# Output projection of window attention as three split passes, placed later in the turn, and image statistics in swapped turns

**Profiler page.** One profiled execution on the slowest core, in us unless ns is written; L12 is line 12 of the kernel. 1 busy time (PEld: TensorE's weight loads), 2 busy tenths in 40 slices (PEclk: granted clock), 3 DMA queues, 4 the chain that ended last, 5 costly groups with the idle time before them and its releaser, 6 DMA issues.

```text
span 2587.4 us, 111806 instructions
## 1 busy us (share of the span) xinstructions
PE 2443.7 (94%) x45884; PEld 2110.6 (82%) x45884; DVE 2154.8 (83%) x4424; ACT 2136.7 (83%) x3757; POOL 1833.4 (71%) x1826
## 2 busy tenths in 40 slices
PE   3999789989998999899899999999999999999999
PEld 2777567766776777798799999999999999999998
DVE  5899789978997888667788888888888888888885
ACT  2778678767776787566599999999999999999998
POOL 2555455545555555566488888888888888888888
PEclk9999999999999999999899999999999999999999
DMA  4222122212221111344201111111111111100000
GB/s 148 80 83 81 46 94 78 78 61 94 78 78 47 58 50 51 106 131 123 85 29 43 37 38 43 40 43 37 38 44 40 43 37 38 43 26 22 21 18 25
DMA packets 55800, 152.28 MB, mean 59 GB/s; under 512 B 6608, under 2 KB 20944, under 8 KB 55632
## 3 DMA queue, kind: packets, MB, share of 16 engines
q1 hardware_dynamic: 55632, 149.93, 17.7%
HBM read 98.52 MB, written 51.38 MB: 58 GB/s over the span
## 4 chain that ended last, share of the span: by engine, by line
PE 84%; ACT 6%; DVE 6%; issue 3%; POOL 0%; DMA 0%; SPq 0%; DVEq 0%; POOLq 0%; ACTq 0%
PE bank L1321 11%; PE bank L1323 10%; PE bank L1322 10%; PE quad_banks L1321 8%; PE quad_banks L1322 8%; PE quad_banks L1323 8%; PE bank L1389 5%; PE quad_banks L1378 4%; PE bank L1404 3%; PE quad_banks L1482 3%; PE bank L1340 3%; PE bank L1482 3%; ACT prob L682 2%; PE bank L1310 2%; DVE vx L990 2%
## 5 line engine op out<-in xcount | busy, mean ns | idle before, releaser
L618 POOL TENSOR_TENSOR hl<-hf,hh 128x448 fp32r<-128x448 f32 x896 | 1025.8, 1158 | 168.2 <-ACT hf L817 154.9
L1197 DVE SCALAR_TENSOR_TENSOR bank<-oring,dw,bank 128x448 f32<-128x448 f32 x896 | 615.0, 686 | 20.0
L816 ACT ACTIVATE hh<-quad_banks,fc1i 128x448 fp32r<-128x448 f32 x896 | 582.4, 650 | 54.7 <-PE quad_banks L1323 46.0
L817 ACT ACTIVATE hf<-quad_banks,fc1i 128x448 f32<-128x448 f32 x896 | 583.7, 652 | 0.0
L1321 PE MATMUL quad_banks<-t1h,w_hi 128*128 128x448 f32 x896 | 328.5, 367 | 5.6 <-DVE t1l L1216 5.6
L1322 PE MATMUL quad_banks<-t1h,w_lo 128*128 128x448 f32 x896 | 328.1, 366 | 0.0
L1323 PE MATMUL bank<-hl,w_hi 128*128 128x448 f32 x896 | 327.9, 366 | 0.0
L1323 PE MATMUL quad_banks<-t1l,w_hi 128*128 128x448 f32 x896 | 327.6, 366 | 0.0
L1322 PE MATMUL bank<-hh,w_lo 128*128 128x448 f32 x896 | 327.4, 365 | 0.0
L1321 PE MATMUL bank<-hh,w_hi 128*128 128x448 f32 x896 | 327.1, 365 | 0.0
L529 POOL TENSOR_TENSOR xn_lo<-xn,xn_hi 128x512 fp32r<-128x512 f32 x112 | 128.1, 1144 | 191.9 <-ACT xn_hi L660 191.9
(11 more groups left out here) (195 smaller groups left out, 6064.5 us busy)
## 6 DMA issues: line engine op xcount, KB each, us to landing
ximg<-x SPq DMA_DIRECT2D x112, 448.0 KB, 3.4
ximg<-x_in SPq DMA_DIRECT2D x56, 448.0 KB, 3.4
x<-ximg SPq DMA_DIRECT2D x56, 448.0 KB, 2.5
y_out<-yb SPq DMA_DIRECT2D x112, 224.0 KB, 2.0
xs<-x_in SPq DMA_DIRECT2D x42, 448.0 KB, 3.4
wm<-wm_in SPq DMA_DIRECT2D x1, 512.0 KB, 5.4
w1f<-w_in SPq DMA_DIRECT2D x1, 512.0 KB, 8.7
w<-w_in SPq DMA_DIRECT2D x1, 512.0 KB, 9.6
```

Source lines behind the costliest of these rows:

```text
L618: g.tensor_tensor(hl[:, k, :], hf[:, k, :], hh[:, k, :].bitcast(F32), ALU.subtract).then_inc(hl_ready, 1)
L816: a.activation(hh[:, j, :], p, ACT.Gelu, bias=bias)
L817: a.activation(hf[:, j, :], p, ACT.Gelu, bias=bias).then_inc(hf_ready, 1)
L1197: m = d.scalar_tensor_tensor(acc, src, dw[:, k:k + 1], acc, ALU.mult, ALU.add)
```

**Starting point.**

- median of 3 runs: 2585.65 us (2583.84 to 2588.34)
- the profiled execution, own time / span: 2589.18 us / 2587.4 us
- PE (TensorE matmul) busy: 2443.7 us (94%)
- DVE (VectorE) busy: 2154.8 us (83%)
- ACT (ScalarE) busy: 2136.7 us (83%)
- POOL (GpSimd) busy: 1833.4 us (71%)
- stretch 400 to 700 us, busy of 300: PE 278.71, DVE 264.48, ACT 225.25, POOL 163.37

**Reference program.**

```python
def attention_block(x, ln_gamma, ln_beta, w_qkv, b_qkv, w_out, b_out):   # 8x8 windows, 8 heads of 16
    ...
    xn = (win - mu) * rsqrt(var + 1e-5) * ln_gamma + ln_beta
    q, k, v = split(xn @ w_qkv.T + b_qkv)
    attn = softmax(einsum('nhqd,nhkd->nhqk', q * scale, k))
    o = einsum('nhqk,nhkd->nhqd', attn, v)
    o = o.transpose(0, 2, 1, 3).reshape(-1, T, C)
    o = o @ w_out.T + b_out                      # the projection that the change touches
    ...
# x: (4, 128, 112, 112) float32; gn: group norm, 32 groups
x = x + attention_block(gn(x), ...)
x = x + linear_attention_and_mlp_block(gn(x), ...)   # needs the statistics of the new x
return x
```

**Patch.** The output projection was one fp32 matmul of `wout` with `ot` into bank 4, between the two halves of the attention matmuls. It becomes three matmuls of rounded (float32r) high and low parts: high by high, low weight by high, high weight by low. It goes into bank 7 and stands after the transposed scores and ahead of the values. ScalarE writes `ot` twice, once rounded; GpSimd subtracts for the low part (`ot_low`); the copy of the result (`ob_evac`) comes after the exponentials and the residual at the end of GpSimd's turn. On VectorE the statistics of a finished strip move from the turn with `gg` 1 to the one with `gg` 0, one strip further back, and those of the next image the other way. `kv`, of the second stage, is laid over other memory. GpSimd's two casts and `ln_rstd` keep their order; the memory of `kv` and the weight parts `wos` are set up once.

```diff
--- before.py
+++ after.py
@@ -55,6 +55,7 @@
 FC1_BANKS = 3
 FC2_LAG = 4
 CTX_LAG = 2
+KV_BASE = 12 * 1024
 XQ = 4
 X0_FLIGHT = 7
 X0_AHEAD = 4
@@ -104,6 +105,7 @@
         kvb = sb("kvb", [P, NIMG, 2 * P])
         qb = sb("qb", [P, NIMG])
         wvs = sb("wvs", [P, 2, P // 2])
+        wos = [sb(f"wo_{n}", [P, P], F32R) for n in ("hi", "lo")]
         pws = [sb(f"pw_{n}", [P, 2, P], F32R) for n in ("hi", "lo")]
         ctxs = [sb(f"ctx_{n}", [P, NIMG, P], F32R) for n in ("hi", "lo")]
         ident16 = sb("ident16", [P, P], BF16)
@@ -138,6 +140,11 @@
             k = PAR.index(name)
             return par[:, k:k + 1]
 
+
+        stack_k = ExitStack()
+        sb("kv_below", [P, KV_BASE], F32, stack_k)
+        kv = sb("kv", [P, 2, 4, 2, 2, P], F32, stack_k)
+        stack_k.close()
 
         stack_b = ExitStack()
         xs = sb("xs", [P, STRIP], F32, stack_b)
@@ -161,6 +168,7 @@
         rden = sb("rden", [P, 2, 4, 8], F32, stack_b)
         oh = sb("oh", [P, 2, 512], F32, stack_b)
         ot = sb("ot", [P, 2, 512], F32, stack_b)
+        ots = [sb(f"ot_{n}", [P, 2, 512], F32R, stack_b) for n in ("hi", "lo")]
         ob = sb("ob", [P, 2, 512], F32, stack_b)
 
         stack_s = ExitStack()
@@ -171,7 +179,6 @@
 
         tsth = sb("tsth", [P, 2, STRIP], F32R, stack_b)
         tstl = sb("tstl", [P, 2, STRIP], F32R, stack_b)
-        kv = sb("kv", [P, 2, 4, 2, 2, P], F32, stack_b)
         stack_b.close()
 
         oring = sb("oring", [P, RING, QW])
@@ -250,6 +257,7 @@
         oh_ready = [sem(f"oh_ready{n}") for n in range(2)]
         ot_mm = sem("ot_mm")
         ot_ready = sem("ot_ready")
+        otl_ready = sem("otl_ready")
         out_mm = sem("out_mm")
         ob_ready = sem("ob_ready")
         x1_ready = sem("x1_ready")
@@ -322,7 +330,8 @@
                     step((i * STRIPS + s) * 2 + gg, i, s, gg, near)
             for i in range(NIMG):
                 strip(i, 0)
-                with eng.Fori(1, GN_STRIP) as s:
+                strip(i, 1)
+                with eng.Fori(2, GN_STRIP) as s:
                     strip(i, s)
                 strip(i, GN_STRIP)
                 strip(i, GN_STRIP + 1)
@@ -550,6 +559,13 @@
                 cast_q(0, 0)
                 cast_k(0, 0)
 
+            def ot_low(G, gg):
+                n = P * GROUP_PAIRS[gg]
+                pool.wait_ge(ot_ready, G + 1)
+                hold(pool)
+                g.tensor_tensor(ots[1][:, gg, 0:n], ot[:, gg, 0:n],
+                                ots[0][:, gg, 0:n].bitcast(F32), ALU.subtract).then_inc(otl_ready, 1)
+
             def residual(G, s, gg):
                 pool.wait_ge(ob_ready, G + 1)
                 hold(pool)
@@ -560,20 +576,21 @@
                 ng = 1 - gg
                 if near(1):
                     xn_low(G + 1, ng)
-                if gg == 0 and near(2):
-                    ln_rstd(G + 2, gg)
                 if near(-2):
-                    residual(G - 2, strip_back(i, s)[1], gg)
-                if gg == 1 and near(2):
+                    ot_low(G - 2, gg)
+                if near(2):
                     ln_rstd(G + 2, gg)
                 if near(1):
                     cast_q(G + 1, ng)
                     cast_k(G + 1, ng)
                 if at_norms(i, s) and gg == 0:
                     gn_coef(i + 1, norms_at(i))
+                if near(-2):
+                    residual(G - 2, strip_back(i, s)[1], gg)
 
             def epilogue():
                 for gg in range(2):
+                    ot_low(NG - 2 + gg, gg)
                     residual(NG - 2 + gg, STRIPS - 1, gg)
 
             gn_coef(0, ((0, 0),))
@@ -629,7 +646,8 @@
         def _(act):
             a = nc.scalar
             act.wait_ge(consts_loaded, 16 * NCONST)
-            a.activation(pws[0][:], wm[:, 0:2, :], ACT.Copy).then_inc(weights_hi, 1)
+            a.activation(pws[0][:], wm[:, 0:2, :], ACT.Copy)
+            a.activation(wos[0][:], wmat("wout"), ACT.Copy).then_inc(weights_hi, 1)
             act.wait_ge(par_ready, 1)
 
             def late_high():
@@ -687,12 +705,14 @@
 
                 n = P * GROUP_PAIRS[gg]
                 act.wait_ge(ot_mm, G + 1)
-                a.activation(ot[:, gg, 0:n], bank[4][:, 0:n], ACT.Identity, bias=v("bv")).then_inc(ot_ready, 1)
+                a.activation(ots[0][:, gg, 0:n], bank[4][:, 0:n], ACT.Identity, bias=v("bv"))
+                a.activation(ot[:, gg, 0:n], bank[4][:, 0:n], ACT.Identity, bias=v("bv"))\
+                    .then_inc(ot_ready, 1)
 
             def ob_evac(G, gg):
                 n = P * GROUP_PAIRS[gg]
                 act.wait_ge(out_mm, G + 1)
-                a.activation(ob[:, gg, 0:n], bank[4][:, 0:n], ACT.Identity, bias=v("bout"))\
+                a.activation(ob[:, gg, 0:n], bank[7][:, 0:n], ACT.Identity, bias=v("bout"))\
                     .then_inc(ob_ready, 1)
 
             def prologue():
@@ -709,7 +729,6 @@
                 ng = 1 - gg
                 if near(-2):
                     ot_evac(G - 2, gg)
-                    ob_evac(G - 2, gg)
                 if near(3):
                     if at_norms(i, s) and gg == 1:
                         act.wait_ge(gcoef_ready, i + 2)
@@ -718,6 +737,8 @@
                     q_evac(G + 1, ng)
                     k_evac(G + 1, ng)
                 exps(G, gg)
+                if near(-2):
+                    ob_evac(G - 2, gg)
                 if near(2):
                     xn_evac(G + 2, gg)
                 if i == 0 and at_norms(i, s) and gg == 0:
@@ -898,6 +919,7 @@
             dve.wait_ge(weights_hi, 1)
             d.tensor_copy(wvs[:].rearrange("p e (j d) -> p e j d", j=QUADS),
                           wmat("wv").rearrange("p (j e d) -> p e j d", j=QUADS, e=2))
+            d.tensor_tensor(wos[1][:], wmat("wout"), wos[0][:].bitcast(F32), ALU.subtract)
             d.tensor_tensor(pws[1][:], wm[:, 0:2, :], pws[0][:].bitcast(F32), ALU.subtract).then_inc(weights_lo, 1)
             for k, name in enumerate(("s1", "s2")):
                 d.tensor_scalar(obc[:, k, :], cmat("ident"), par_(name), None, ALU.mult)
@@ -1079,9 +1101,9 @@
                     ln_moments(G + 2, gg)
                 if near(-1):
                     normalise(G - 1, ng, 0)
-                if gg == 1 and near(-2):
-                    strip_stats(*strip_back(i, s), G - 1)
-                if i + 1 < NIMG and gg == 0 and not (isinstance(s, int) and (s == 0 or s >= GN_STRIP)):
+                if gg == 0 and near(-4):
+                    strip_stats(*strip_back(*strip_back(i, s)), G - 2)
+                if i + 1 < NIMG and gg == 1 and not (isinstance(s, int) and (s == 0 or s >= GN_STRIP)):
                     next_stats(i, s + 2)
                 if near(2):
                     ln_norm(G + 2, gg)
@@ -1097,6 +1119,7 @@
             def epilogue():
                 normalise(NG - 1, 1, 1)
                 normalise(NG - 1, 1, 0)
+                strip_stats(NIMG - 1, STRIPS - 2, NG - 2)
 
             for s in range(X0_AHEAD, STRIPS):
                 m = x0_stats(s)
@@ -1400,8 +1423,8 @@
 
             def out_project(G, gg):
                 n = P * GROUP_PAIRS[gg]
-                pe.wait_ge(ot_ready, G + 1)
-                mm(bank[4][:, 0:n], wmat("wout"), ot[:, gg, 0:n], start=True, stop=True).then_inc(out_mm, 1)
+                pe.wait_ge(otl_ready, G + 1)
+                split_mm(bank[7][:, 0:n], [w[:] for w in wos], [x[:, gg, 0:n] for x in ots]).then_inc(out_mm, 1)
 
             def prologue():
                 ln_transpose(0, 0)
@@ -1426,12 +1449,12 @@
                     score_rows(G, gg, near(-1))
                 if near(-1):
                     pe.wait_ge(v_ready, G)
+                    if near(-3):
+                        pe.wait_ge(ob_ready, G - 2)
                     attend(G - 1, ng, 1)
                 if near(2):
                     pe.wait_ge(xn_ready, G + 2)
                     ln_transpose(G + 2, gg)
-                if near(-2):
-                    out_project(G - 2, gg)
                 if near(-1):
                     attend(G - 1, ng, 0)
                 if norms:
@@ -1444,9 +1467,15 @@
                         pe.wait_ge(oh_ready[1], G)
                     project_q(G + 1, ng)
                     if near(-2):
-                        pe.wait_ge(ob_ready, G - 1)
+                        pe.wait_ge(ot_ready, G - 1)
                     project_k(G + 1, ng)
                 score_cols(G, gg)
+                if near(-2):
+                    if near(1):
+                        pe.wait_ge(q_ready, G + 2)
+                    else:
+                        pe.wait_ge(oh_ready[1], G)
+                    out_project(G - 2, gg)
                 if near(-1):
                     pe.wait_ge(oh_ready[0], G)
                 project_v(G, gg)
@@ -1454,15 +1483,17 @@
                     ln_back(G + 2, gg)
 
             def epilogue():
-                pe.wait_ge(ob_ready, NG - 2)
                 out_transpose(NG - 2, 0)
```

(7 more changed lines are left out.)

**Predicted.** One loop of waits through TensorE and VectorE was taken to set each attention turn. Delays ahead of the values less gained margins lose 0.36 us a pair, 20 us over 56 pairs: 2585.65 + 20 = 2605 us, range 2582 to 2622.

**Outcome.** New time over old: 1.0279, so slower.

| | before | after |
|---|---|---|
| median of 4 runs | 2585.19 us (2583.84 to 2588.34) | 2657.97 us (2655.82 to 2662.17) |
| ratio to before | | 1.0279, 95% interval 1.0266 to 1.0291 |
| span of the profiled execution | 2587.4 us | 2656.3 us |
| start of the last exponential | 1057.8 us | 1120.4 us |
| one pair of turns in the steady part (starts of exponentials) | 8.39 + 8.46 = 16.85 us | 8.81 + 9.06 = 17.87 us |

The change is slower by 72.8 us. Of the 68.9 us between the two spans, 62.1 lie between the first and the last exponential of the attention stage, 6.4 behind the last one and 0.5 ahead of the first; the later stages run alike (GpSimd's 896 subtractions for the MLP take 1158 ns each before and 1160 ns after).

The account below looks back on a forecast made before the run.

Parts of the forecast that it names:

- That VectorE's part would end last after the change: Window-attention loop: with the output projection out of TensorE's part, VectorE's copy, maxima and normalised half end last, limiting the gain.
- The margins that would be gained, 0.33 and 0.43 us: Next query projection: TensorE began it 0.33 and 0.43 us after VectorE's half was ready; only these are gained.
- The cost ahead of the values, 0.54 and 0.69 us: Three passes ahead of the values delay VectorE's part in full: 0.69 us for four pairs, estimated 0.54 for three.
- The 0.1 us taken off because the maxima had waited for the row scores: Turn with 0.54 us delay: its loss of about 0.2 us is cut by 0.1, maxima having waited for row scores.
- Added work on ScalarE and GpSimd fits into idle time: ScalarE's added copy and GpSimd's added subtraction were claimed to fit into idle time; no cost was counted.
- Moving the statistics keeps VectorE's sum: Moving strip statistics between turns was claimed to leave VectorE's summed work unchanged; no cost was counted.
- The strongest way to the other side, TensorE's total work alone sets the turn: Attention turns: three pairs save 0.22 us, four an estimated 0.3, some 30 us in all, hence 2556 us; faster 0.2.

**Why the direction was right and the size far too small.**

**The cause.** The output projection was moved from a place where it ran beside VectorE's maxima and normalisation to one where everything waits for it: ahead of the values. From the start of the exponentials to the end of the copy of the values took 1.98 and 2.48 us before (the two kinds of turn) and takes 2.71 and 3.37 us after, 0.73 and 0.89 us more. Those are the lengths of the projection on the chain of waits (0.37 + 0.18 + 0.17 and 0.43 + 0.23 + 0.23 us). From the copied values to the end of the first pass of the next query projection it gave back 0.31 us (3.63 to 3.32) and 0.29 us (3.32 to 3.03), since VectorE's maxima and normalised half end last there. The net, 0.42 and 0.60 us, is what the turns grew by (8.39 to 8.81 and 8.46 to 9.06), 1.02 us a pair, some 57 us over 56 pairs. With one fp32 matmul in the new place and none of the added operations the kernel took 2664.9 us; with that matmul back in the old place, and the added operations kept, 2601.6 us. The difference of 63 us is the place. It was shown from the other side too: halving the row maxima took 59 us off the kernel after, and left the steady turns before as they were.

**Which steps failed.** The forecast was a loss of 20 us, 0.36 us a pair; the profiled executions differ by 68.9 us and a pair by 1.02 us. Three terms account for it: the cost ahead of the values was sized 0.39 us a pair too low (22 us in all), the time from the end of VectorE's work to the start of the matmul that waits for it was put at nothing, where it is 0.14 us twice a pair (16 us), and the edges of the images and both ends of the stage had no term (12 us). The mechanism and the direction were right.

**That VectorE's part would end last after the change.** Right. TensorE waited for the normalised half 27 times in the stretch from 700 to 1,000 us, where before it did once.

**The margins that would be gained, 0.33 and 0.43 us.** Each was read as the distance from the end of VectorE's multiplication to the start of the query projection. That is the gain only if the matmul could start at once when VectorE ends last, and it starts 0.14 us later, in both kinds of turn. So 0.43 became 0.29, and 0.33 would have become 0.19 but for the next point. The first pass itself adds nothing to the miss: from its start to its end it took 0.42 and 0.47 us before and 0.41 and 0.47 us after. The Trainium skill, "TensorE: Matmul & The Clock Gate", section "Single matmul latency", gives a warm bf16 matmul alone (398 + N) / 2.4 ns, which is an estimated 166 ns above its N columns. The trace agrees that a pass alone takes longer than its spacing in a row: for these rounded passes 0.47 against 0.23 us at 512 columns.

**The cost ahead of the values, 0.54 and 0.69 us.** Mis-sized, and the largest miss: it measured 0.73 and 0.89 us. Three passes were counted at their spacing in a row, but the first stands behind 32-row score matmuls and took 0.37 or 0.43 us. With two of the passes left out the pair became shorter by 0.82 us, exactly their spacing, so the second and third were sized well and the first was not.

**The 0.1 us taken off because the maxima had waited for the row scores.** Right. Before, the values of this kind of turn were copied by 704.74 us, and the maxima began 0.15 us later, just behind the row scores (L1358):

```profile
704.36 0.43 PE L1358 MATMUL quad_banks<-k,q 32*64 32x128 bf16 x32 [0.31 <-ACT prob L682]
...
704.89 2.29 DVE L997 TENSOR_REDUCE mx<-quad_banks 128x32 bf16<-128x2048 f32 x1
```

After, the values came last, at 707.88 us, and the maxima began 0.03 us behind them:

```profile
707.12 0.43 PE L1381 MATMUL quad_banks<-k,q 32*64 32x128 bf16 x32
...
707.91 2.29 DVE L1019 TENSOR_REDUCE mx<-quad_banks 128x32 bf16<-128x2048 f32 x1
```

So 0.12 us of the delay were absorbed, and the gains come out of the rows: 0.33 - 0.14 + 0.12 = 0.31 and 0.43 - 0.14 = 0.29 us.

**Added work on ScalarE and GpSimd fits into idle time.** Right for the new place: without it a pair of turns was longer by 0.28 us, which is what the fp32 matmul takes more than the three passes. It depends on the order, though. With the projection in the old place and the two copies in the order of the change, the matmul waited 31 times, 10.4 us in all from 700 to 1,000 us, and the kernel took 2640.8 us; with the copy first that releases the matmul it took 2601.6 us.

**Moving the statistics keeps VectorE's sum.** Right for steady turns and incomplete for the whole. Alone it left them at 8.38 and 8.44 us, and still cost 16.7 us by the medians (2600.5 against 2583.8 us); between the profiled executions 10.7 us lie at the edges of the images. The prediction had no term for them. The swap needs one more strip of each image unrolled, 20 more packets of instructions were loaded, and the granted clock at the edges was lower; which of these costs the 10.7 us stays open.

**The end of the stage.** 6.4 us come behind the last exponential, and the prediction had no term for it. The chain of waits after, 1,119 to 1,144 us, shows the last two projections one behind the other:

```profile
1127.65 0.37 PE bank L1344
1128.02 0.43 PE bank L1345
1128.45 0.44 PE bank L1346
...
1129.78 0.82 POOL ximg L573
1130.60 0.40 issue
1131.00 1.00 POOL ot_lo L566
...
1132.14 0.66 PE bank L1344
```

GpSimd adds the residual of the last group but one before it makes the last low part, and TensorE waits. That is not what makes the 6.4 us: with one fp32 matmul in the new place and no low part at all, 1,535.3 us passed behind the last exponential, against 1,535.9 after and 1,529.6 before. The two with the longer end have both projections behind all the attention work, and TensorE at the lower clock there, as the last section shows; which of the two costs the 6.4 us stays open.

**The sum.** 57 us from the turns, 6.4 from the end, 0.5 ahead of the first exponential and a rest of 5 at the edges make the 69 us between the spans. The edges did not simply add: the swap alone brought 10.7 us there, and in the kernel after the 43 edge intervals grew by 28.0 us, 0.5 us for each as in steady turns (21.5) and 6.5 more.

**The strongest way to the other side, TensorE's total work alone sets the turn.** It did not happen, but there may be something in it: with the maxima halved in both kernels a pair of turns took 16.50 us after the change against 16.83 before it, so 0.33 us were saved once VectorE was out of the way. The prediction had put TensorE's saving at about 0.5. That these 0.33 us are that saving is argued and not shown.

**What to carry to other kernels.**

Where two engines work side by side, from a result that both start from to a point that needs both, moving work off the longer side gains only down to the other side, and the work is paid in full where it lands if nothing runs beside it there; price both ends from the chain, and ask what else starts from the result that the work is put ahead of. When the other engine comes to end last, take the time from its end to the start of what waits for it off the margin (0.14 us here). Price the first of a group of matmuls that follows matmuls of another shape by its own length on the chain, not by its spacing in a row. These two made 0.28 and 0.39 us a pair here, together more than the forecast net of 0.36. Count the iterations at the edges and the drain of the loop as terms of their own, with the clock that TensorE is granted there.

**What the runs showed of the hardware.**

A rounded (float32r) pass of 128x128 by 512 columns takes 0.23 us in a row and 0.43 to 0.47 us on the chain behind small score matmuls or a wait; 384 columns 0.17 or 0.18 and 0.37 to 0.41 us. The fp32 matmul of 512 columns took 1.05 us behind the same score matmuls, so three rounded passes save only 0.16 us there, and 0.12 us at 384 columns (0.84 against 0.72). From the end of VectorE's multiplication to the start of the matmul that waited for it passed 0.14 us.

After 2.71 us of waiting at the end of the stage, up to 1,127.1 us, the second and third pass of 512 columns took 0.43 and 0.44 us, about twice the 0.23 us of the busy stage. The granted clock goes with it: it is 1.00 up to 1,127 us and 0.50, the 1.2 GHz level, in the window from 1,132 to 1,136 us. Windows of the kernel after (stretch, length, busy time and instructions of PE, PEld, DVE, ACT and POOL, granted clock, DMA share, GB/s):

```profile
1123.00:1127.00 4.00, 1.25 (x96) 1.09 (x96) 3.80 (x10) 0.79 (x2) 1.73 (x2) 1.00 0.01 4
1127.00:1130.00 3.00, 1.74 (x6) 0.95 (x6) 1.09 (x3) 1.09 (x3) 0.22 (x1) 0.60 0.33 133
1132.00:1136.00 4.00, 3.19 (x9) 2.45 (x10) 0.41 (x2) 2.44 (x5) 1.77 (x2) 0.50 0.29 100
```

The slower clock lengthens the end of the stage too: by 0.2 us a pass, and by 1.9 us in the three pairs of matmuls behind the passes, which followed each other at 1.28 to 1.30 us and in the kernel before, at a granted clock of 1.00, at 0.66 to 0.67 us. With one fp32 matmul in the new place the clock was 0.50 there as well, and that matmul took 1.72 us where it took 1.05 in the busy stage. How much of the 6.4 us this makes can't be read off, as the kernel before waits for something else at this point.

The kernel after is at the lower clock more often at the edges of the images as well: 0.92, 0.93, 0.94 and 0.93 in the four stretches between and behind the steady ones, against 0.96, 0.98, 0.98 and 0.93 before. In the steady stretches both have 1.00, so the growth of a steady turn has nothing to do with the clock. What brought the clock down at the edges no run was made to show.
